# Expert routes with fixed slot ranges and batch-wise scatters, and weights of a keyed layer loaded one layer earlier

**Profile.** The page is one execution under the profiler, slowest core; times in us unless marked ns, Lnnn a source line. Parts: engine busy times, 40 slices in busy tenths (PEclk is TensorE's granted clock), DMA queues, the critical chain, the costliest instruction groups (busy, mean ns, idle before and its releaser), DMA issues. The chain is left out here.

```text
span 1531.4 us, 25832 instructions
## 1 busy us (share of the span) xinstructions
PE 1047.5 (68%) x7408; PEld 866.7 (57%) x7409; DVE 842.2 (55%) x2933; ACT 611.7 (40%) x1095; POOL 573.3 (37%) x725
## 2 busy tenths in 40 slices
PE   3267318569999519849998259999998877405850
PEld 1156317557887309837885138888887765304640
DVE  2367633468876322258984777777775125512432
ACT  1111103326666303236775157777777413202320
POOL 1011142243321043344430286777777001063226
PEclk9655558859999759969999579999999969557995
DMA  7100001430000001110000200000000030011212
GB/s 250 25 21 18 5 28 48 129 148 15 12 8 2 5 30 43 50 50 15 16 5 1 91 1 1 1 1 0 1 1 0 1 123 12 5 44 45 59 53 76
DMA packets 58003, 55.09 MB, mean 36 GB/s; under 512 B 18065, under 2 KB 53681, under 8 KB 56370
## 3 DMA queue, kind: packets, MB, share of 16 engines
q1 hardware_dynamic: 52370, 30.79, 6.9%
q10 hardware_dynamic: 1440, 14.71, 2.4%
q0 software_dynamic: 4096, 8.40, 1.9%
HBM read 40.12 MB, written 13.63 MB: 35 GB/s over the span
## 5 line engine op out<-in xcount | busy, mean ns | idle before, releaser
L1905 POOL TENSOR_SCALAR pk_ones_y<-pk_iota,pk_y_t 128x128 f32<-128x128 f32 x256 | 228.3, 910 | 95.0 <-DVE pk_y_t L2074 95.0
L1605 ACT ACTIVATE h_p_t<-h_st_ps 128x512 f32<-128x512 f32 x256 | 148.4, 600 | 71.8 <-PE h_st_ps L1388 69.0
L1337 POOL CAST h_k_alone<-h_k_rows 32x512 fp32r<-32x512 f32 x128 | 78.2, 611 | 149.2 <-PE h_st_ps L1388 99.7
L1374 PE MATMUL h_sn_ps<-h_k_alone,h_q_rows 128*128 128x256 f32 x512 | 124.4, 328 | 7.9 <-DVE h_neg_max L1717 3.0
L1388 PE MATMUL h_st_ps<-h_q_less,h_k_alone 128*128 128x256 f32 x512 | 126.4, 331 | 2.0 <-ACT h_p_t L1605 1.9
L1945 PEld LDWEIGHTS pk_g_ps<-pk_by_token,pk_ones_y 128*128 128x128 f32 x1024 | 115.6, 192 | 0.4
L1945 PE MATMUL pk_g_ps<-pk_by_token,pk_ones_y 128*128 128x64 f32 x1024 | 115.2, 275 | 0.0
L1717 DVE CUSTOM_DVE_ANT_0 h_masked<-h_sn_ps,h_mask_q 128x256 f32<-128x256 f32 x256 | 96.1, 421 | 29.8 <-PE h_sn_ps L1374 25.1
L1935 PE MATMUL pk_d_ps<-pk_xn_t,pk_down 128*128 128x256 f32 x384 | 91.2, 395 | 14.2 <-ACT pk_acts L1973 14.2
L1374 PEld LDWEIGHTS h_sn_ps<-h_k_alone,h_q_rows 128*128 128x128 f32 x512 | 83.8, 201 | 29.6 <-DVE h_neg_max L1721 11.4
L1388 PEld LDWEIGHTS h_st_ps<-h_q_less,h_k_alone 128*128 128x128 f32 x512 | 89.0, 192 | 8.2 <-ACT h_p_t L1605 3.7
(11 more groups left out here) (416 smaller groups left out, 2497.0 us busy)
## 6 DMA issues: line engine op xcount, KB each, us to landing
f_w<-in_f_w ACTq DMA_DIRECT2D x4, 2048.0 KB, 9.8
f_w<-in_f_w ACTq DMA_DIRECT2D x1, 4096.0 KB, 12.6
slots_x<-all_zeros SPq DMA_DIRECT2D x1, 2560.0 KB, 13.0
f3e_xs<-slots_x SPq DMA_DIRECT2D x40, 64.0 KB, 1.8
slots_y<-f3e_ys SPq DMA_DIRECT2D x40, 64.0 KB, 1.6
h_place<-in_heads_place SPq DMA_DIRECT2D x2, 1024.0 KB, 4.9
h_ctx_t<-in_ctx_t SPq DMA_DIRECT2D x16, 128.0 KB, 2.4
f0e_xs<-slots_x SPq DMA_DIRECT2D x24, 64.0 KB, 1.8
```

Of the source, the lines that this page charges most:

```text
L1337: last = nc.gpsimd.tensor_copy(k_alone[rows, c % 2, gp * 2:gp * 2 + 2, hh, :], k_rows[rows, gp * 2:gp * 2 + 2, :])
L1374: last = nc.tensor.matmul(sn_ps[n % 2][:, g, :], q_rows[:, c % 2, gp * 2 + g, qt * P:(qt + 1) * P], k_alone[:, c % 2, gp * 2 + g, hh, :], ...
L1605: nc.scalar.activation(p_t[:, n % 8], st_ps[n % 2][:], ACT.Exp, scale=hw.scale).then_inc(p_ready, 1)
L1905: last_one = nc.gpsimd.tensor_scalar(out=ones_y[:, j, 1, group, :], in0=iota[:], scalar1=y_t[:, 1, group:group + 1], scalar2=None, op0=ALU ...
```

**Starting point.**

| what | value |
|---|---|
| median of 3 runs | 1527.03 us (1526.36 to 1529.17) |
| profiled execution, own time | 1533.14 us |
| its span in the profile | 1531.4 us |
| TensorE / VectorE / ScalarE / GpSimd busy | 68% / 55% / 40% / 37% of the span |
| granted TensorE clock, mean | 0.81 |
| route f0: first issue; experts' first load | 172.55; about 232.0 us |
| one batch in route f1: two normalising ops, two transposes, copy, logits | 0.43 + 0.43, 0.69, 0.38, 0.93 us |
| zero fill of the slot table, 2560 KB, issue to landing | 13.0 us |
| first use of ScalarE by the mLSTM gates | 19.84 us |
| keyed layer: start; TensorE's first matmul, after a DMA wait | 841.60; 846.71 us |
| keyed layer: first normalising op on VectorE, beside a 6.91 us memset on GpSimd | 6.93 us |
| one tile of the f3 experts, about 1440 us | 2.1 us |

**Reference program.**

```python
x = x + _L0_xattn_ref(_layernorm(x), ctx, ctx, ...)          # mLSTM
x = x + _L0_ffn_ref(_layernorm(x), ...)                      # f0: argmax of 8, relu experts, FFN 512
x = x + _L1_xattn_ref(_layernorm(x), ctx, ctx, mask, ...)    # 16 heads
x = x + _L1_ffn_ref(_layernorm(x), ...)                      # f1: argmax of 8, gated experts, times the top probability
x = x + _L2_xattn_ref(_layernorm(x), ctx, ctx, ...)          # 16 heads
x = x + _L2_ffn_ref(_layernorm(x), ...)                      # keyed layer
x = x + _L3_xattn_ref(_layernorm(x), ctx, key_mask, ...)     # one head
x = x + _L3_ffn_ref(_layernorm(x), ...)                      # f3: top 2 of 8, gated experts, FFN 256
```

```python
top_idx = argmax(x @ gate_w.T + gate_b + expert_bias)
for e in range(8):
    y = relu(x @ w1[e] + b1[e]) @ w2[e] + b2[e]
    out = out + (top_idx == e) * y
```

**Modification.** Each expert gets 2048 fixed slot rows, so a token's slot is known from a running count, and each batch is scattered right after it is chosen. The table that says which expert and which first row a tile of the experts stage has is made last, and the sync engine reads that first row from it into a register for every load and store. Both DRAM tables grow from 40 x 128 to (8 x 16 + 8) x 128 = 17,408 rows and both are filled with zeros, by ScalarE's queue behind the loads of f0's weights and no longer by the sync engine's in the first block. Route constants come in two DMAs, not seven. The keyed layer's weights are loaded during the attention ahead of it.

```diff
+SLOTS = (E * NT + AHEAD * 2) * P
+class Route:
+    def moments(self, dve, c):
+        for t in range(c * TB, (c + 1) * TB):
+            self.steps.step(self.nc.vector.bn_stats(self.stats[:, t, :], self.x[:, t, :]))
+        self.steps.settle()
+        ...
+    def turn_x(self, pe, c):
+        pe.wait_ge(self.norm_ready, c + 1)
+        if c >= len(self.banks):
+            pe.wait_ge(self.placed, c - len(self.banks) + 1)
+        for t in range(TB):
+            last = self.nc.tensor.transpose(self.bank(c)[:, t * P:(t + 1) * P], self.xn[:, c * TB + t, :], self.ident[:])
+        last.then_inc(self.transposed, 1)
+    def choose(self, dve, c):
+        ...
+        dve.wait_ge(self.logits_done, c + 1)
+        ...
+        for t in range(c * TB, (c + 1) * TB):
+            r.step(nc.vector.max(self.top[:, t, :], self.logits[:, t, :]))
+        r.settle()
+        for t in range(c * TB, (c + 1) * TB):
+            r.step(nc.vector.max_index(self.top_at[:, t, :], self.top[:, t, :], self.logits[:, t, :]))
+        r.settle()
+        ...
+        nc.vector.tensor_tensor(self.taken[:, now, 1, :], self.taken[:, now, 0, :], both[:, 0, :],
+                                ALU.add).then_inc(self.both_ready, 1)
+    def rank(self, pe, c):
+        pe.wait_ge(self.both_ready, c + 1)
+        ...
+        self.nc.tensor.matmul(at, self.ones[:], self.taken[:, c % 2].rearrange("p t e -> p (t e)"), start=True, stop=False)
+        self.nc.tensor.matmul(at, self.before[:], self.seen(c).rearrange("p t e -> p (t e)"),
+                              start=False, stop=True).then_inc(self.counted, 1)
+    def place(self, dve, c):
+        ...
+        dve.wait_ge(self.counted, c + 1)
+        ...
+        r.link(nc.vector.tensor_reduce(self.slot[:], self.picked[:], AX.X, ALU.add))
+        nc.vector.tensor_copy(self.hold.slot[:, :, c * TB:(c + 1) * TB], self.slot[:]).then_inc(self.placed, 1)
+        dve.wait_ge(self.taken_ready, c + 1)
+    def scatter(self, pool, c):
+        pool.wait_ge(self.placed, c + 1)
+        if c == 0:
+            pool.wait_ge(Memory.zeroed, 32)
+        for t in range(c * TB, (c + 1) * TB):
+            for k in range(self.mix.k):
+                self.nc.gpsimd.indirect_dma_start(
+                    out=self.slots_x[:, :], out_offset=bass.IndirectOffsetOnAxis(ap=self.hold.slot[:, k, t:t + 1], axis=0),
+                    in_=self.xn[:, t, :], in_offset=None).then_inc(Memory.scattered, 16)
 def mixture_route(nc, a, x, ident, mix, hold, slots_x):
         def _(pool):
-            pool.wait_ge(slots_ready, 1)
-            pool.wait_ge(xn_ready, B + 2)
-            pool.wait_ge(Memory.zeroed, 16)
-            for k in range(K):
-                for t in range(NT):
-                    nc.gpsimd.indirect_dma_start(...)
+            route.set_power(pool)
+            route.deviate(pool, 0, 2)
+            route.deviate(pool, 2, 2)
+            for c in range(B):
+                route.scatter(pool, c)
+                if c < 2:
+                    route.deviate(pool, 4 + 2 * c, 2)
+            route.scattered(pool)
         def _(pe):
+            route.turn_x(pe, 0)
+            for c in range(B):
+                route.score(pe, c)
+                if c + 1 < B:
+                    route.turn_x(pe, c + 1)
+                route.rank(pe, c)
+            route.total(pe)
         def _(dve):
+            route.set_up(dve)
+            for c in range(4):
+                route.moments(dve, c)
+            route.normalise(dve, 0, 2)
+            for c in range(B):
+                if c + 1 < B:
+                    route.normalise(dve, c + 1, 2)
+                route.choose(dve, c)
+                if c < 4:
+                    route.moments(dve, c + 4)
+                route.place(dve, c)
+            route.gaps(dve)
+            route.tables(dve)
+            route.scores(dve)
 def mixture_experts(nc, a, ident, mix, hold, slots_x, slots_y):
                 need(sync, xt_done, s - AHEAD + 1)
-                sync.dma_start(xs[:, b, :], slots_x[bass.ds(s * P, P), :]).then_inc(row_in[b], 16)
+                first = sync.value_load(hold.start[0:1, bass.ds(s, 1)], min_val=0, max_val=SLOTS - P)
+                sync.dma_start(xs[:, b, :], slots_x[bass.ds(first, P), :]).then_inc(row_in[b], 16)
                 ...
+                    first = sync.value_load(hold.start[0:1, bass.ds(s, 1)], min_val=0, max_val=SLOTS - P)
                     sync.wait_ge(y_ready, s + 1)
-                    sync.dma_start(slots_y[bass.ds(s * P, P), :], ys[:, r, :]).then_inc(row_out[r], 16)
+                    sync.dma_start(slots_y[bass.ds(first, P), :], ys[:, r, :]).then_inc(row_out[r], 16)
 def keyed_layer
-        @block.sync
-        def _(sync):
-            for t, n in ((w_q, "pk_w_q"), (keys, "pk_keys"), (iota, "iota")):
-                sync.dma_start(t[:], a[n]).then_inc(first_in, 16)
-            for t, n in ((down, "pk_down"), (up, "pk_up")):
-                sync.dma_start(t[:], a[n]).then_inc(const_in, 16)
             norm_power_set(nc, pool, nb)
-            pool.wait_ge(first_in, 48)
                 ...
-                if isinstance(t, int) and t < 0:
+                if isinstance(t, int) and t == 0:
                     nc.gpsimd.memset(by_token[:], 0.0).then_inc(const_set, 1)
                 if now:
+                    if isinstance(t, int) and t == 0:
+                        pool.wait_ge(first_in, 48)
 def build(nc, a, out):
-                sync.wait_ge(zeros_set, 1)
-                sync.dma_start(slots_x.rearrange("(n p) d -> p n d", p=P),
-                               zeros[:].unsqueeze(1).to_broadcast([P, MOST_SLOTS // P, D])).then_inc(Memory.zeroed, 16)
+                def later_loads(engine):
+                    weights.start_loads(engine)
+                    for slots in (slots_x, slots_y):
+                        engine.dma_start(slots.rearrange("(n p) d -> p n d", p=P),
+                                         zeros[:].unsqueeze(1).to_broadcast([P, SLOTS // P, D])).then_inc(Memory.zeroed, 16)
+                mlstm_gates(nc, a, x, ident, xn_t, cols, later_loads)
+            keyed = KeyedWeights(nc, a, layer)
+            heads_layer(nc, a, x, ident, zeros, HEADS2, MIX1, weights, slots_y, keyed.start_loads)
+            keyed_layer(nc, a, x, ident, keyed)
```

More of the change, by code:

```diff
@@ L600, in mixture_route @@
 def mixture_route(nc, a, x, ident, mix, hold, slots_x):
     from contextlib import ExitStack
-    K = mix.k
     with ExitStack() as stack:
         mem = Memory(nc, stack, mix.name + "r")
[L606 to L664, removed]
@@ L665, in mixture_route @@
+        route = Route(nc, mem, a, x, ident, mix, hold, slots_x, 2)
         block = stack.enter_context(nc.Block())
@@ L668, in _ @@
         def _(sync):
-            for t, n in ((router, mix.name + "_router"), (router_b, mix.name + "_router_b"), (before, "before"),
-                         (iota_e, "iota_e"), (iota_s, mix.name + "_iota_s"), (keep, "keep"), (tile_starts, "tile_starts")):
-                sync.dma_start(t[:], a[n]).then_inc(const_in, 16)
+            route.load(sync)
         @block.gpsimd
         def _(pool):
-            nc.gpsimd.memset(power[:], -0.5).then_inc(rstd_ready, 1)
-            pool.wait_ge(moments_ready, NT)
@@ L677, in _ @@
[L677 to L680, removed]
-            pool.wait_ge(slots_ready, 1)
-            pool.wait_ge(xn_ready, B + 2)
-            pool.wait_ge(Memory.zeroed, 16)
-            for k in range(K):
-                for t in range(NT):
-                    nc.gpsimd.indirect_dma_start(
-                        out=slots_x[:, :], out_offset=bass.IndirectOffsetOnAxis(ap=hold.slot[:, k, t:t + 1], axis=0),
-                        in_=xn[:, t, :], in_offset=None).then_inc(Memory.scattered, 16)
@@ L733, in _ @@
-            if K == 2 or mix.top_probability:
-                act.wait_ge(gap_ready, 1)
-                nc.scalar.activation(exp_gap[:], gap[:], ACT.Exp).then_inc(exp_ready, 1)
+            for c in range(B):
+                route.keep_x(act, c)
+            route.exponents(act)
         @block.vector
         def _(dve):
[L739 to L751, removed]
-                add.then_inc(logits_ready, 1)
@@ L754, in _ @@
-            for t in range(NT):
-                nc.vector.bn_stats(stats[:, t, :], x[:, t, :]).then_inc(steps_done, 1)
-            dve.wait_ge(steps_done, NT)
-            for t in range(NT):
-                nc.vector.bn_aggr(mean_var[:, t, :], stats[:, t, :]).then_inc(moments_ready, 1)
-            dve.wait_ge(moments_ready, NT)
-            dve.wait_ge(const_in, 7 * 16)
-            dve.wait_ge(rstd_ready, 3)
-            def turn(b, j, before):
-                dve.wait_ge(transposed, b + 1)
-                dve.wait_ge(xn_ready, b + 1)
-                norm = Steps(dve, norm_steps, b, 1)
-                norm.link(nc.vector.tensor_tensor(xn_now[:, j], x[:, bass.ds(b * TB, TB), :],
```

(131 more changed lines are left out.)

188 lines of the change are left out of this document (181 added, 7 removed).

**Forecast.** The prediction saw routes without overlap, scattering only after all slots were known, and a larger fill holding ScalarE as the price. Sum: 1527 - 14 - 14 - 30 - 5 - 4 + 33 + 7 = 1500 us, range 1465 to 1532.

**Effect.** Run time went down by 0.85%.

The kernel after takes 1516.43 us (median of 6 runs, 1513.30 to 1518.78), the kernel before beside it 1528.17 us (6 runs, 1526.36 to 1533.61). The ratio is 0.9915, with a 95% interval of 0.9899 to 0.9932: 11.7 us faster, where 27 us were forecast. The profiled execution of after has a span of 1515.0 us; the one of before was a slower one of its runs, so the spans differ by 16.4 us, 5 more than the medians.

The account below looks back on a forecast made before the run.

Parts of the forecast that it names:

- The overlap in f0 and f1: Routes f0 and f1: scatters hide behind choosing batches at 3.7 us each; 44 us against 58.5, saving 14 us each.
- moments: Routes: 3 us for moments, counted in the 44 us estimated for f0 and f1.
- Route f3: Route f3: paced by GpSimd, 52 us against 82.0, saving 30 us.
- 9 + 39.3 + 3: Route f3's estimated time after the change, written as 52 us; the 39.3 us is the scatters' issue alone.
- The keyed layer: Keyed layer: its 5 us wait for its weights goes, saving 5 us.
- The fill: ScalarE's queue: second fill holds ScalarE 30 us until the first is nearly written, plus 3 us for slowed small transfers: +33.
- the start: Start of the kernel: leaving the fill out of it saves about 4 us.
- The 3 us for slowed small transfers: Small transfers are slowed by the second fill, costing 3 us, part of the fill's +33.
- Register loads and unrolled code: Experts: two more register loads per tile on the sync engine and the unrolled code cost about 7 us.
- The strongest way to slower: ScalarE held for both fills, 60 us not 30, and batch chain 4.5 us not 3.7: about 1542 us; slower overall 0.11.

**Why the prediction was right in direction and wrong in size.**

**The main cause of the outcome.** Three routes became shorter, by 57.2 us together, because rows are scattered while later batches are chosen. Most of it was given back: 34.8 us at the start of the kernel, where a DMA issue held ScalarE and small transfers ran beside the fills, and 15.7 us in the stages of the f0 and f3 experts, where the sync engine's register loads made it the slowest engine of the loop. With the scatters held back until all slots were known, the kernel took 1572.8 us instead of 1516.4, with the second fill issued after the gates 1491.9, and with the register loads taken out 1496.6. No run took out both costs at once.

**The overlap in f0 and f1, forecast at 14 us each: right.** 16.2 and 17.6 us were measured. A batch takes 3.6 us in f1 (eight slot casts from 545.7 to 570.9 us), forecast 3.7. The 3 us that the forecast added for moments (the means and variances for the normalising) do not show beside this: 9.3 us to the first batch's slots, 25.2 for the seven others and 6.4 to the first load are the 40.9 us of route f1, where 44 were forecast.

**Route f3, forecast at 30 us: too high, 23.4 measured.** The mechanism was right, GpSimd's pace of 1.26 us a scatter sets it. The forecast's terms, 9 + 39.3 + 3, come to 51.3 us (it wrote 52), and 58.6 were measured. They were short in three places: the first scatter came 10.2 us after the start and not 9, GpSimd's work on the later batches' variance broke the row of scatters twice (42.2 us from the first one's start to the last one's, not 39.3), and from there to the first load it was 6.2 us, not 3.

**The keyed layer, forecast at 5 us: too low, 12.1 measured** with the attention behind it. The prediction counted the wait for the weights and overlooked a memset that the change also moves. In the kernel before, this large memset on GpSimd ran beside VectorE's first normalising op, as the table of the kernel before shows:

```profile
847.81 6.91 POOL L1899 MEMSET pk_by_token<- 128x8192 f32 x1
847.88 6.93 DVE L130 TENSOR_SCALAR pk_xn<-all_x,pk_ln_mean_var,pk_ln_rstd 128x128 f32<-128x128 f32 x1 [5.36 <-POOL pk_ln_rstd L157]
```

After, the memset comes one turn later and the same op takes 0.35 us:

```profile
850.68 0.35 DVE L130 TENSOR_SCALAR pk_xn<-all_x,pk_ln_mean_var,pk_ln_rstd 128x128 f32<-128x128 f32 x1 [1.24 <-POOL pk_ln_rstd L157]
...
853.36 6.92 POOL L1980 MEMSET pk_by_token<- 128x8192 f32 x1
```

The first transposes come 4.9 us after the layer's start, before 13.4. The move of the memset was not run by itself, so how these 8.5 us split between it and the weights stays open. The other 3.6 come later and are not traced; over this stage TensorE's granted clock was 0.91 against 0.89, and its busy time 3.4 us shorter. The Trainium skill, "SBUF — State Buffer", section "SBUF: two separate sides", has VectorE and GpSimd share one pair of ports that is locked and not divided. These rows agree with it: VectorE's op ended at 854.81 us and the memset at 854.72.

**The fill, forecast at +33 less 4 for the start: mechanism right, size short, +34.8 measured.** ScalarE was held 38.2 us where 30 were forecast. The rate was nearly right, about 290 GB/s with rows of 512 bytes where 300 were assumed. Left out were the 4.7 MB of f0's weights, which stand ahead of the fills on the same queue: 8.9 MB at 290 GB/s are 31 us, but the first fill took 41.7 us to land. With fills in long pieces, 17 rows or 8.7 KB each, the first one landed 34.3 us after its issue behind the weights, and 24.1 us after it where the weights had long landed. The number of pieces counts more than the bytes: with the long pieces the hold was 8.0 us for the same 17.8 MB. The 3 us for slowed small transfers were 5.4 here (12.2 us from the first issue of the gates' rows to their use, against 6.8). The earlier start gave 5.1 (ScalarE computed from 14.7 us, not 19.8, with the second fill moved behind the gates), and between ScalarE's first instruction and the rows' first issue lay 23.0 us instead of 26.8. So 38.2 + 5.4 - 5.1 - 3.7 = 34.8 us. The small transfers' share rises when the hold is taken away: with the second fill issued after the gates, the rows took 15.5 us, and from their first use to the attention's first matmul it took 23.0 us where it had been 14.4. So that run was only 24.5 us faster than the kernel after.

**Register loads and unrolled code, forecast at +7: this is the step that failed most, 17.9 measured by stages and 19.9 with the register loads taken out.** By stages it is 3.6, 2.2 and 12.1 us in f0, f1 and f3, the first two with the attention behind them. The 2.2 of f1 (269.0 to 271.2 us) are no more than the spread of that stage over the six kernels of the experiments, 269.8 to 272.3 us, and its tiles took 59.4 us without the register loads and 59.8 with them. In f0 the tiles took 47.1 us without them and 53.7 with them, 6.6 us, more than the stage's 3.6; what gave the rest back was not traced. The prediction named one figure for the loads and the code and did not work it out from the sync engine's own time for a tile: two issues of 0.34 us and two register loads with what belongs to them, 0.88 us each, are 2.4 us, over the 2.07 us that a tile of f3 took. In f1, with 2.55 us a tile, the same loads cost 0.4 us in all. Taken out, they gave 19.9 us; made and not used, the f3 experts took 108.0 us, within a microsecond of the kernel after. The Trainium skill, "DMA: Bandwidth & Descriptors", section "Latency and other measured facts", puts a tensor load at about 600 ns at least. Here the load's own row is shorter, 268 ns in the median, and register operations of 152 ns stand beside it; with the other short rows they make up an estimated 0.6 of the 0.88 us, and the rest has no row. The rows of the kernel after:

```profile
L971 SPq FUSED_REGOPS  x152: 46/152/183, 250.3 to 1458.6; - x152
...
L971 SPq TENSOR_LOAD <-f3h_start x40: 263/268/454, 1360.1 to 1458.4; - x40
```

**The sum.** By stages, the terms were off by +11 (registers), +6 (fill) and +7 (route f3), and by -6 (routes f0, f1) and -7 (keyed layer): 11 us in all, on a forecast of 27. By the medians it is 15, as the profiled execution of the kernel before was about 5 us slower than its median. A gain of 69 us and a loss of 53 stand against each other here, so an error of a fifth in either is 11 to 14 us, most of what is left between them. That the total still lay between the forecast's 1465 and 1532 us owes much to errors of both signs.

**The strongest way to slower** was that ScalarE is held for both fills, 60 us. It was held until 52.8 us, when the first fill was nearly written (landed at 55.7 us), and went on while the second ran (landed at 87.7 us): what was held is the issue behind the first fill, and nothing stood behind the second.

**What to carry to other kernels.**

Before a large DMA with many small pieces is put on the queue of a computing engine, ask what that engine issues next: here the issue behind such a DMA held the engine for 38.2 us. Make the pieces long (8.0 us), or put one such DMA at a place where no small transfers are on the path; moving it all to a stage with loads of its own costs too: with long pieces, both fills behind the gates took 1508.7 us and both ahead of them 1490.4.

When a loop gets a register load for each turn, add up the issuing engine's whole turn and hold it against the loop's period. Waiting times of that engine in the profile are the room it has: here some 37 us over 40 tiles, 0.9 us a tile, where the two loads took 1.8.

**What the runs showed of the hardware.**

- An issue behind a DMA of 17,408 pieces of 512 bytes, with the weights' loads ahead of it, stood 38.2 us in ScalarE's queue; behind one of 1,024 pieces of 8.7 KB with the same loads ahead 8.0 us; behind the same long pieces with nothing ahead of them, 0.68 us.
- Fills of 512-byte pieces ran at about 290 GB/s (the DMA view of the kernel after, 30 to 85 us, from about 37 us on), fills of 8.7 KB pieces at about 425 (the same view of the kernel with long pieces ahead of the gates, 30 to 70 us).
- Small transfers on the sync queue beside a fill on the other queue: eight row transfers that take 6.8 us alone took 12 to 15.5 us, and their issues on the sync engine up to 1.80 us each, against 0.62. One 128 KB load was waited for 19.5 us beside fills of long pieces. The Trainium skill, "DMA: Bandwidth & Descriptors", section "Queues, rings and completion order", says that each DMA engine takes turns between queues a packet at a time. The rows of the gates agree: with long pieces ahead of the gates they were slowed, but used at 64.08 us, 8 us before the second fill landed. Of the 128 KB loads of context beside the fills issued behind the gates, one issued at 69.63 us landed after 12.3 us with the fills still running. The next, issued at 81.27 us, was used only at 103.99, and the second fill landed at 103.0 (57.63 + 45.4). Why that one took so long, no run here shows.
- Scatters issued by GpSimd beside a busy VectorE took 958 ns in the median, as they did alone.
